# Moving a quarter of a selective scan's outer products to TensorE and a quarter of its C products to GpSimd, and splitting the FFN's down products into high and low parts

## What was changed

In the Mamba layer states 12 to 15 are treated apart. For tiles 2 to 7 their outer products are made by TensorE: du is transposed (two transposes, later four), ScalarE copies it to SBUF, and one 512-column float32 product with diagonals of B writes them to a PSUM bank, from which VectorE scans them in a third scan instruction. Their decays are in SBUF, in two buffers. GpSimd makes 12 states of the outer products, and the C product of states 12 to 15 for tiles 0 to 5. In the FFN 12 of the 14 down tiles are split: ScalarE copies weights and activations to fp32r (high), VectorE subtracts (low), TensorE does three fp32r products instead of one float32 product. The rows of zeros and scales get other buffers; three instead of four are loaded during the scans.

```diff
+SPLIT = 12
+NQ = 3 * N // 4
...
+        def states(i, part):
+            if i < 2 or part == 0:
+                return slice(part * N // 2, (part + 1) * N // 2)
+            return slice(N // 2, NQ) if part == 1 else slice(NQ, N)
...
 # GpSimd
+            pool.wait_ge(q["spn_ok"], 2)
+            for m in range(N - NQ):
+                n = R + NQ + m
+                last = pool.tensor_scalar(b_diag[:, m, :], ident[:], sp[:, n:n + 1], None, ALU.mult)
+            last.then_inc(q["bd_ok"], 1)
...
+            def last_states(i, n):
+                pool.tensor_tensor(dBu[i % 3][:, n, :], dBu[i % 3][:, n, :], C_b[:, n, :],
+                                   ALU.mult).then_inc(q["yc_pool"], 1)
             for i in range(2, DT):
                 pool.wait_ge(q["yc_ok"], parts_before(i - 1))
+                pool.wait_ge(q["scan_ok"], scans_before(i - 1))
+                pool.wait_ge(q["bb_act"], 7)
+                last_states(i - 2, slice(NQ, N))
...
-                pool.tensor_tensor(dBu[i % 3][:], B_b[:], du[:, i:i + 1, :].to_broadcast([P, N, T]),
+                pool.tensor_tensor(dBu[i % 3][:, 0:NQ, :], B_b[:, 0:NQ, :], du[:, i:i + 1, :].to_broadcast([P, NQ, T]),
...
 # ScalarE
+            def take_turned(k):
+                act.wait_ge(q["dT_filled"], k + 1)
+                act.activation(du_T[:, (0, 2)[k]:(2, 6)[k], :], du_turned(k), ACT.Copy).then_inc(q["dT_ok"], 1)
...
                 decays(i, 0)
+                if i < 4:
+                    take_turned(i - 2)
                 decays(i, 1)
+                decays(i, 2)
...
+            weight_high(0)
+            weight_high(1)
             for m in range(ffn_groups()):
...
+                if GI * m < SPLIT:
+                    weight_high(GI * m + 2)
+                    weight_high(GI * m + 3)
+                    act.wait_ge(q["h_part"], m + 1)
+                    act.activation(h_H[:, GI * m:GI * m + GI, :], h_T[:, GI * m:GI * m + GI, :],
+                                   ACT.Copy).then_inc(q["h_high"], 1)
+                    for i in range(GI * m + 4, min(GI * m + 6, SPLIT)):
+                        weight_high(i)
...
 # VectorE
+                if part == 2:
+                    dve.wait_ge(q["dBu_pe"], i - 1)
+                dve.tensor_tensor_scan(flat, decay(i, part).rearrange("p n t -> p (n t)"),
+                                       flat if part < 2 else banks[5][:, :], 0.0, ALU.mult, ALU.add).then_inc(q["scan_ok"], 1)
...
-                times_c(i, 0, N if i < DT - 2 else N // 2, 2)
+                times_c(i, 0, NQ if i < DT - 2 else N // 2, 2)
...
+                if whole:
+                    weight_low(GI * m)
+                    zero_unit()
+                    weight_low(GI * m + 1)
+                    zero_unit()
                 dve.wait_ge(q["fs_a"], m + 1)
-                for _ in range(4 if m < ffn_groups() - 1 else 0):
-                    zero_unit()
                 dve.wait_ge(q["up_filled"], m + 1)
                 dve.tensor_tensor(hs, f_sig[m % 2][:, 0:n], banks[2 * (m % 2) + 1][:, 0:n],
                                   ALU.mult).then_inc(q["h_part"], 1)
+                if whole:
+                    weight_low(GI * m + 2)
+                    zero_unit()
+                    dve.wait_ge(q["h_high"], m + 1)
+                    tiles = h_T[:, GI * m:GI * m + GI, :]
+                    dve.tensor_tensor(h_L[:, GI * m:GI * m + GI, :], tiles, h_H[:, GI * m:GI * m + GI, :].bitcast(F32),
+                                      ALU.subtract).then_inc(q["h_low"], 1)
+                    weight_low(GI * m + 3)
+                    zero_unit()
...
 # TensorE
+            def turn(k):
+                pe.wait_ge(q["du_ok"], 2 + k)
+                pe.wait_ge(*((q["gs_ok"], 2) if k else (q["scan_ok"], scans_before(2))))
+                for m in range(2 * k + 2):
+                    last = pe.transpose(du_turned(k)[:, m, :], du[:, 2 + 2 * k + m, :], ident[:])
+                last.then_inc(q["dT_filled"], 1)
+            def outer_quarter(i):
+                pe.wait_ge(q["dT_ok"], 1 if i < 4 else 2)
+                pe.wait_ge(q["scan_ok"], scans_before(i))
+                pe.matmul(banks[5][:, :], du_T[:, i - 2, :], b_diag[:, :, :].rearrange("p n t -> p (n t)"),
+                          start=True, stop=True).then_inc(q["dBu_pe"], 1)
...
             for i in range(DT):
+                if 2 <= i < DT - 1:
+                    outer_quarter(i + 1)
...
                 pe.matmul(banks[6 + i % 2][:, 0:T], d_diag[:, i, :], u_c[:, i, :], start=True, stop=False)
+                if 1 <= i <= 2:
+                    turn(i - 1)
+                if i == 1:
+                    outer_quarter(2)
...
+                    if i < SPLIT:
+                        pe.wait_ge(q["wd_low"], i + 1)
+                        pe.wait_ge(q["h_low"], m + 1)
+                        mm3(banks[5][:, :], h_H[:, i, :], h_L[:, i, :], down_high(i), down_low(i), first, False)
+                        continue
```

More of the change, by code:

```diff
@@ L143, in build @@
         homes += [at(vl_at + 2 * ZB * i, f"rows_late{i}", [P, 2, D], I32) for i in range(6)]
+        homes += [at(o, f"rows_last{i}", [P, 2, D], I32) for i, o in enumerate((q_at + 4096, kl_at + KD * I * 4 + D * 4))]
         w_gate = at(k_at, "w_gate", [P, KD - 1, I])
@@ L168, in build @@
         sig = at(vl_at + 20480, "sig", [P, DT, T])
+        b_diag = at(k_at + tail, "b_diag", [P, N - NQ, P])
+        du_T = at(k_at + tail + 2048, "du_T", [P, DT - 2, P])
         d_diag = at(kl_at + tail + D * 4, "d_diag", [P, DT, P])
@@ L184, in build @@
         assert ffn.at <= rows_at
+        h_H = at(scan_at + 8 * ZB, "h_H", [P, SPLIT, T], F32R)
+        assert scan_at + 8 * ZB + SPLIT * T * 4 <= rows_at
+        h_L = at(r_at + 2 * GI * T * 4, "h_L", [P, IT, T], F32R)
+        w_dnL = at(vh_at, "w_dnL", [P, IT - 1, D], F32R)
+        w_dnH = [at(o, f"w_dnH{i}", [P, D], F32R)
+                 for i, o in enumerate((zs, q_at, *(scan_at + 2 * ZB * i for i in (0, 2, 3, 1)), *(vl_at + 2 * ZB * i for i in range(6))))]
         pairs = [pair(f"bank{i}") for i in range(4)]
@@ L194, in build @@
             "x_in wk_in wv_in wo_in0 wo_in1 wout_in winu_in wing_in wing_late wx_in par_in ctx_in0 ctx_in1 wq_in0 wq_in1 "
-            "zs_in0 zs_in1 zs_in2 zs_in3 zs_in4 zs_in5 zs_in6 zs_in7 zs_in8 zs_in9 zs_in10 zs_in11 zs_in12 zs_in13 wgate_in wup_in wdn_in out_done "
+            "zs_in0 zs_in1 zs_in2 zs_in3 zs_in4 zs_in5 zs_in6 zs_in7 zs_in8 zs_in9 zs_in10 zs_in11 zs_in12 zs_in13 zs_in14 zs_in15 wgate_in wup_in wdn_in out_done "
             "consts pads stat_ok rstd_ok xn_ok wk_split wv_split ctx_split wraw_free wq_free raw_free "
@@ L200, in build @@
             "ssm_filled sq_ok rms_ok spn_ok tr_filled dt_ok dt_one diag_ok delta_filled dl_a delta_ok du_ok "
-            "bb_filled bb_act bb_dve zero_ok dA_ok dBu_dve dBu_pool scan_ok yc_ok yc_pool y_filled x_new y2_ok y2_used x2_ok "
-            "gate_filled up_filled fs_a h_part down_filled fin_ok act_seq dve_seq"
+            "bb_filled bb_act bb_dve zero_ok dA_ok dBu_dve dBu_pool dBu_pe bd_ok dT_filled dT_ok scan_ok yc_ok yc_pool y_filled x_new y2_ok y2_used x2_ok "
+            "gate_filled up_filled fs_a h_part h_high h_low wd_high wd_low down_filled fin_ok act_seq dve_seq"
         ).split()
@@ L284, in build @@
             slots += [turn[i % len(turn)] for i in range(owner[:by_pool].count(h))]
-        slots += [1, 2] + list(range(4, 14)) + [1, 2]
+        slots += [1, 2] + [4, 6, 7, 5] + list(range(8, 16))
         def rows_landed(u):
@@ L306, in scales_at, with down_high, down_low @@
             return homes[slots[u]][:, 1, :].bitcast(F32)
+        def down_high(i):
+            return w_dnH[i][:]
+        def down_low(i):
+            return w_dnL[:, i, :]
         def scaled_by_dve(u):
@@ L336, in parts_before, with scans_before, du_turned @@
             return i + (i > 0)
+        def states(i, part):
+            if i < 2 or part == 0:
+                return slice(part * N // 2, (part + 1) * N // 2)
+            return slice(N // 2, NQ) if part == 1 else slice(NQ, N)
+        def scans_before(i):
+            return 2 * i + max(0, i - 2)
         def decay(i, part):
             if i == 0:
-                return dA0[:, part * N // 2:(part + 1) * N // 2, :]
-            return pairs[2 * part][:, :].rearrange("p (n t) -> p n t", n=N // 2)
+                return dA0[:, states(i, part), :]
+            if part == 2:
+                return dA0[:, N // 2 + 4 * (i % 2):N // 2 + 4 * (i % 2) + 4, :]
+            n = states(i, part)
+            return pairs[2 * part][:, 0:(n.stop - n.start) * T].rearrange("p (n t) -> p n t", t=T)
+        def du_turned(k):
+            return banks[(5, 3)[k]][:, 0:(2 * k + 2) * T].rearrange("p (i t) -> p i t", t=T)
         block = ctx.enter_context(nc.Block())
@@ L431, in _ @@
             sp_q.wait_ge(q["scan_ok"], 2)
-            for _ in range(4):
+            for _ in range(3):
                 load_unit()
@@ L497, in _ @@
```

(60 more changed lines are left out.)

## The program it belongs to

```python
# Mamba layer, after projection, convolution and the three norms
delta = softplus(dt @ Wdt.T + dt_bias)                      # (t, d)
def step(state, xs):
    d_t, B_t, C_t, u_t = xs
    dA = exp(d_t[..., None] * A)                            # decay, (d, n)
    state = dA * state + (d_t * u_t)[..., None] * B_t[:, None, :]
    return state, einsum('bdn,bn->bd', state, C_t)
y = (scan(step) + u * D_param) * silu(gate)
x = x + y @ W_out.T
# FFN
w = (imatrix - zeros) * scales                              # for gate, up, down
x = x + (silu(xn @ gate_w) * (xn @ up_w)) @ down_w
```

## The kernel as it stood

| | |
|---|---|
| median of 3 runs | 361.39 us (361.07 to 361.6) |
| the profiled execution | 360.63 us, span 358.8 us |
| TensorE busy | 335.8 us, 94% of the span |
| VectorE, ScalarE, GpSimd busy | 244.8, 183.1, 180.6 us |
| 255 to 270 us: busy TensorE, VectorE, ScalarE, GpSimd | 10.67, 14.76, 14.05, 4.54 of 15 us, granted clock 0.89 |
| 285 to 300 us: the same | 11.59, 15.00, 9.88, 10.25 of 15 us, clock 1.00 |
| 330 to 345 us: the same | 15.00, 11.71, 0.60, 0.00 of 15 us, clock 1.00 |
| outer product on GpSimd, 2048 elements | 4530 ns each |
| chain that ended last | PE 74%, DVE 13%, issue 7% |

### One profiled run, no edit

The page is one execution under the profiler, slowest core; times in us unless marked ns, Lnnn a source line. Parts: engine busy times, 40 slices in busy tenths (PEclk is TensorE's granted clock), DMA queues, the critical chain, the costliest instruction groups (busy, mean ns, idle before and its releaser), DMA issues.

```text
span 358.8 us, 5677 instructions
## 1 busy us (share of the span) xinstructions
PE 335.8 (94%) x2085; PEld 285.2 (79%) x2085; DVE 244.8 (68%) x399; ACT 183.1 (51%) x429; POOL 180.6 (50%) x146
## 2 busy tenths in 40 slices
PE   7899999999989999999999999999966887999996
PEld 6799999999968777677777667699965766889962
DVE  2837454856679868778785454664999999758820
ACT  4444533336366675476558746255999777030000
POOL 1364657579217763798399357790055777100000
PEclk9999999999999999999999999999989999999999
DMA  7734401200077359799947798994007000095000
GB/s 261 256 101 144 145 6 58 74 0 2 0 211 197 106 152 292 235 158 254 369 162 220 271 312 289 307 378 181 2 0 236 2 0 2 0 271 199 2 0 29
DMA packets 26253, 52.79 MB, mean 147 GB/s; under 512 B 3025, under 2 KB 18513, under 8 KB 25714
## 3 DMA queue, kind: packets, MB, share of 16 engines
q1 hardware_dynamic: 23920, 47.84, 43.2%
q10 hardware_dynamic: 2306, 4.59, 3.9%
HBM read 52.16 MB, written 0.26 MB: 146 GB/s over the span
## 4 chain that ended last, share of the span: by engine, by line
PE 74%; DVE 13%; issue 7%; DMA 2%; ACT 2%; POOL 1%; SPq 0%; DVEq 0%; ACTq 0%; POOLq 0%
PE bank L1003 16%; PE bank L1005 15%; PE bank L1004 15%; DVE dBu L931 8%; PE bank L1322 7%; PE bank L1039 4%; PE bank L1064 4%; PE bank L1303 3%; DMA w_raw<-in_wv 2%; PE bank L1028 2%; PE bank L1189 2%; PE bank L1198 1%; DVE dBu L938 1%; PE bank L1010 1%; PE bank L1105 1%
## 5 line engine op out<-in xcount | busy, mean ns | idle before, releaser
L855 DVE TENSOR_TENSOR PL<-bank,PH 128x512 fp32r<-128x512 f32 x68 | 46.4, 687 | 24.2 <-ACT bank L585 20.8
L584 ACT ACTIVATE PH<-bank 128x512 fp32r<-128x512 f32 x68 | 40.7, 599 | 42.7 <-PE bank L1005 42.6
L793 DVE TENSOR_REDUCE part_max<-bank 128x2 f32<-128x512 f32 (+1 forms) x72 | 44.0, 655 | 3.5 <-PE bank L1039 3.3
L498 POOL TENSOR_TENSOR dBu<-B_b,du 128x2048 f32<-128x2048 f32 x6 | 27.2, 4530 | 33.8 <-DVE dBu L938 33.8
L585 ACT ACTIVATE bank<-bank 128x512 f32<-128x512 f32 x68 | 40.3, 593 | 0.0
L1291 PE MATMUL bank<-dBu,ident 128*128 128x128 f32 x256 | 32.6, 287 | 8.1 <-DVE dBu L938 7.9
L1291 PEld LDWEIGHTS bank<-dBu,ident 128*128 128x128 f32 x256 | 31.0, 201 | 9.4 <-DVE dBu L938 9.0
L460 POOL TENSOR_SCALAR HH<-c_raw 128x1024 fp32r<-128x1024 f32 x7 | 19.4, 2772 | 34.6 <-PE bank L1005 21.7
L660 ACT ACTIVATE bank<-delta,a_par 128x127 f32<-128x127 f32 x112 | 33.1, 350 | 6.8 <-DVE dBu L931 6.7
L931 DVE TENSOR_TENSOR_SCAN dBu<-bank,dBu 128x1024 f32<-128x1024 f32 x14 | 31.3, 2271 | 0.0
L1003 PE MATMUL bank<-PH,VH 128*97 128x512 f32 (+1 forms) x70 | 30.0, 429 | 0.0
(11 more groups left out here) (174 smaller groups left out, 784.2 us busy)
## 6 DMA issues: line engine op xcount, KB each, us to landing
c_raw<-in_ctx SPq DMA_DIRECT2D x8, 512.0 KB, 4.5
w_gate<-in_gate_w SPq DMA_DIRECT2D x4, 896.0 KB, 6.2
w_up<-in_up_w SPq DMA_DIRECT2D x4, 896.0 KB, 10.0
w_raw<-in_wq SPq DMA_DIRECT2D x4, 768.0 KB, 4.9
WO<-in_wo SPq DMA_DIRECT2D x4, 768.0 KB, 10.5
w_dn<-in_down_w SPq DMA_DIRECT2D x3, 768.0 KB, 8.3
w_inu<-in_w_in ACTq DMA_DIRECT2D x1, 2048.0 KB, 13.9
w_out<-in_w_out SPq DMA_DIRECT2D x2, 768.0 KB, 6.2
```

The lines of the kernel that those rows point to most:

```text
L498: pool.tensor_tensor(dBu[i % 3][:], B_b[:], du[:, i:i + 1, :].to_broadcast([P, N, T]), ALU.mult).then_inc(q["dBu_pool"], 1)
L584: act.activation(PH[s % NP][:], scores[s % 3][:, :], ACT.Exp, scale=SCALE)
L793: last = dve.tensor_reduce(part_max[:, 2 * m:2 * m + 2, j], bk[:, 0:2 * w].rearrange("p (g t) -> p g t", g=2), AX_X, ALU.max)
L855: dve.tensor_tensor(PL[s % NP][:], scores[s % 3][:, :], PH[s % NP][:].bitcast(F32), ALU.subtract).then_inc(q["pl_ok"], 1)
```

## Expected

The prediction took VectorE to bound the state-space stage and TensorE the FFN. It summed 361.4 - 0.1 (scan stage) - 1.9 (FFN) = 359.4 us, range 358.3 to 361.2 us.

## Measured

The kernel now needs 0.89% less time.

| | before | after |
|---|---|---|
| median, rounds of the first comparison | 361.5 us (361.07 to 361.86) | 357.76 us (357.47 to 359.17) |
| ratio | | 0.9911, 95% interval 0.989 to 0.9931 |
| median of many executions (their number) | 361.21 us (40) | 357.82 us (16) |
| profiled execution, and its span | 360.63, 358.8 us | 357.70, 355.9 us |
| first scan to first gate product | 66.37 us | 65.92 us |

The last two rows are differences of start times: the first scan began at 252.00 and 251.52 us, the first gate product at 318.37 and 317.44, the last addition at 355.67 and 352.74. The whole is 3.4 us faster by the medians of all executions; the two changed stages are 0.45 + 2.00 = 2.45 us shorter in the profiles. Where the other microsecond comes from is the question of the experiments.

What follows compares the result with a forecast made beforehand.

Steps and rivals of the forecast that it cites:

- The FFN term: FFN down products: three fp32r products take 0.70 us against 0.86 us a tile in float32; twelve tiles save 1.9 us.
- The fear that VectorE's 15 extra operations would hold TensorE up: FFN, third group: VectorE falls 3 us behind, with tile 3's stall twice as long: 362.6 us; slower had chance 0.14.
- The steady part of the scans: State-space stage, VectorE-bound: 0.57 us less of C's product in six tiles, 0.06 us more scanning in six: 3.1 us less work.
- its quarter of C: GpSimd in the scan stage: about 1.7 us a tile; with a 3.4 us outer product, 5.1 us fit in 6.2 us.
- The stall at tile 3: Scan stage: ScalarE's second du copy waits for TensorE, delaying part 1's decays; tile 3's scans end about 1.2 us later.
- The sum: Whole kernel: 361.4 us less 0.1 us for the state-space stage and 1.9 us for the FFN, giving 359.4 us.

## Review

### Why the prediction was right in direction and 1.4 us short

The forecast was 359.4 us with a range down to 358.3; the kernel took 357.76 us (357.82 in 16 executions). Faster was right, the size was not: 2.0 us forecast, 3.4 us measured by the medians of 40 and 16 executions, ratio 0.9911 (0.989 to 0.9931). Of the 1.4 us that were missing, 0.1 are the FFN's, 0.35 the scan stage's, and 0.9 stand in no stage of the two profiles. Part of these is chance: six more executions on another chip had a median of 358.46 us, inside the range.

**The cause of the measured outcome.** Of 3.4 us, 2.0 are TensorE's in the FFN and 0.45 are VectorE's in the scan stage; what is left, 0.9 us, is in part TensorE's clock. The first two are differences of stages in the profiles that repeat within 0.02 us (the FFN took 37.30 or 37.31 us with float32 down products and 35.30 to 35.32 with split ones; the scan stage 66.37 and 65.90 to 65.92). The third rests on runs with parts of the change. With the FFN half alone, thus with the old scans, one profile shows the clock at 0.51, that is 1.2 GHz, from 272 to 274 us, after 4 us in which TensorE was busy for 1.24; this made the same scan stage 1.04 us longer, 67.41 us. With the old scans and idle identity products in that gap, TensorE was busy for 2.66 of the 4 us and the clock stayed at 1.00, although it had fallen near 102 and 262 us in both profiles. The mean clock of an execution falls by about 0.005 with each such stretch: three or more of these steps were seen in 28 of 52 executions with the old scans, and in none of 45 with the new scans or with the filled gap. That the new TensorE work keeps the clock up is shown by this.

What it is worth is less sure. In the kernel before, executions with three or more steps took 362.0 us on average (21 of them), those with at most two 360.8 us (18). The whole change is 3.3 us faster than all of them by means, and 2.7 us faster than those with at most two steps (95% interval by resampling 2.2 to 3.2), which holds the 2.45 us of the two stages. So the falls that the change removes are worth about 0.7 us by means, and 0.4 us by medians (3.4 and 3.0 us). That is an estimate: the count of steps doesn't tell where an execution lost its time. The idle products alone don't settle it, since they cost 0.67 us themselves and their kernel came out at 0.9996 (0.9978 to 1.0014) of the one before.

The Trainium skill, "TensorE: Matmul & The Clock Gate", section "What's actually happening", says that the activity monitor runs freely and doesn't start anew with the kernel, so the clock changes at other points from run to run. By that rule the same gap would cost some executions 1 us and others nothing, and the two profiles at 272 us (granted clock 0.51 and 1.00 with 1.24 and 1.01 us of TensorE work in the 4 us ahead) agree.

**The FFN term: right.** It had three fp32r products at 0.70 us against 0.86 us, 1.9 us in all; measured 0.69 us and 2.0 us. The fear that VectorE's 15 extra operations would hold TensorE up was not borne out: the low part of the third group was ready at 346.00 us and wanted at 348.21, 2.2 us ahead where 0.8 had been forecast.

**The steady part of the scans: right, a little generous.** A quarter less of C on VectorE and one more instruction shortened a tile from 6.77 to 6.37 us, 0.40 us where 0.57 - 0.06 = 0.51 had been forecast; the product with C fell from 2.28 to 1.84 us, by 0.44 and not by 0.57. From the first scan to the scan of tile 2 the change had gained 1.02 us (forecast 1.1). GpSimd never held VectorE up; its quarter of C took 1.27 us instead of 1.7.

**The stall at tile 3: right in kind, too large.** The forecast had tile 3's scans end 1.2 us later than before, for want of the second copy of du. Counted from the first scan they ended at 31.53 us against 30.77, 0.76 us later, and three tiles at 0.40 us then gave 1.2 us back: 0.45 us gained in all. The forecast had 0.1, although its own terms, 1.2 against three tiles at 0.51, give 0.3. It had the second part of tile 3's decays ready at 281.6 us, 29.6 us after the first scan; measured 280.62, 29.1 us after it. The four transposes, for which it names no price, are the likely term: counted like float32 products, 0.23 us each, they would take 0.9 us, and they took 0.45 us together. The kernel before held the answer, since its four transposes of the normed x also took 0.45 us (L1171 in its chain of waits):

```profile
317.37 0.45 PE bank L1171 x4
```

With the four transposes put ahead of the outer product and the output products the scan stage became 0.93 us shorter and the kernel 356.68 us, so the stall itself was real. The Trainium skill, "TensorE: Matmul & The Clock Gate", section "Terms", calls TensorE's transpose mode four times faster for float32; here it is twice as fast as a float32 product of the same size (0.11 us against 0.23 us).

**The step that failed.** The sum went from one profile to another kernel as if TensorE's clock were a constant; it puts the clock at nothing without a reason. The profile of before was a lucky execution: 360.63 us, below all three timed ones (361.07 to 361.6), with one stretch at the low clock, where most of 40 executions have two or three. TensorE's gap of 2.4 us ahead of 271.5 us cost nothing in it, so the work that the change puts into this gap was counted as harmless and not as a gain; the runs showed a fall of the clock there, which cost 1.04 us in the one profile that caught it, and executions with three or more steps in 28 of 52 with the old scans and in none of 33 with the new ones.

What stays open: 0.2 us (by means) to 0.6 us (by medians) that neither the stages nor the steps account for; the scatter ahead of the scans is wide enough for it. Only one profile caught a fall near 272 us, so how often it falls there, and not in another gap that the new scans fill too, is not known. The falls near 102 us (in four profiles) lie before anything that the change touches.

### What to carry to other kernels

An idle stretch of a non-critical TensorE is not always free when a dependent burst follows it: here the burst ran at half clock in one profile, took 5.47 us instead of 3.84 and became critical. Work that is moved to TensorE into such a gap can gain twice. Compare the profiled execution's time and mean clock with those of the other executions before taking its gaps for harmless; and when one engine serves several, put what another engine waits for (here four transposes of 0.45 us) ahead of what nobody waits for yet.

### What the runs showed of the hardware

- A float32 transpose of 128 x 128 took 0.11 us from start to start, one record each; a float32 product of the same size takes two records, 0.23 us.
- GpSimd's product of two SBUF operands took 1.27 us for 512 elements and 3.34 us for 1024, more than twice. The longer one ran for its first 1.1 us while VectorE did its own product with C (302.33 and 302.16 us), the shorter ones beside scans or an idle VectorE. No run separates size from company. The Trainium skill, "GPSIMD Engine Reference", section "Key points", names contention with VectorE instructions that have two SBUF inputs; these rows agree with it and don't prove it.
- Executions of the same kernel began their first scan anywhere from 250.77 to 253.12 us, whereas the stages behind repeat within 0.02 us. Two things make up that scatter. The first split product of the keys began at 12.45 to 14.33 us. From there to the first scan it was 238.28 to 238.32 us in the four profiles (of all kernels) without a fall of the clock near 102 us, and 238.76 to 238.82 us in the four with one: that fall cost 0.5 us. Stages measured from their own first instruction compare kernels more sharply than times do.
- A stretch at 1.2 GHz (granted clock 0.50) near 263 us cost nothing: the third tile's scan began 18.33 us after the first scan with it (whole change) and without it (transposes earlier). A fall near 272 us cost 1.04 us.
